# A fused attention and gated network block: the last head projected by tokens, the second norm by ScalarE, keys and loads in another order

## The diff under test

Keys: only the first sequence's four units are transposed among the heads, now at heads 13 to 16; the second sequence's four come between and behind the first two score steps, one of them copied by VectorE. Loads: the two first parts of `wo` come before the first `spread`, the others with `uv` before the second; each later `spread` is followed by two chunks of the network's weights. The last quarters of `uq_a`, `ukT` and the last half of `qr_a` are still issued behind `win_in[0]`. The low parts of the rope weights are made in 4 pieces, not 2. End of the attention: heads 0 to 14 are projected as before; the transposed residual `xT` is loaded and added to their sum by VectorE; the last head is projected by tokens, straight into the bank of rows, and `turn_back` adds the rest there. The second norm reads those rows in PSUM; for the first sequence ScalarE applies it with a scale and a shift that GpSimd makes. The first sequence's gate products come before the second sequence's transposes. The last chunk's hidden values are made one sequence at a time. In the diff below, lines that only declare semaphores, tiles and inputs are left out.

```diff
@@ -61,12 +61,12 @@
-UNIT_HEADS = (9, 10, 11, 12, 13, 14, 15, H)
+UNIT_HEADS = (13, 14, 15, H)
 TURNS = ((0, 5), (5, WIN))
 ...
-CHECKS = {0: (0,), 2: (1,), 4: (2,), 6: (3, 4), 8: (5,), 10: (6, 7), 12: (8, 9), 14: (10,)}
-ROUNDS = {1: (0,), 3: (1,), 5: (2,), 7: (3,), 9: (4, 5), 11: (6,), 13: (7, 8), 15: (9, 10)}
+CHECKS = {0: (0,), 2: (1, 2), 4: (3,), 6: (4, 5), 8: (6,), 10: (7, 8), 12: (9,), 14: (10,)}
+ROUNDS = {1: (0,), 3: (1,), 5: (2, 3), 7: (4,), 9: (5, 6), 11: (7,), 13: (8, 9), 15: (10,)}
@@ -75,12 +75,18 @@
-BACK_BANKS = ((2, 3), DOWN_BANK + 1)
-X1_BANKS = ((0, 1), (2, 4))
+ROW_BANKS = (4, 5)
+FLAG_BANK = 1
+X1_BANKS = ((0, 1), (2, 6))
 ...
 UQ_PARTS = 4
+QR_PARTS = 4
+QR_HIGHS = (1, 3, 7, 10)
+QR_LOWS = (2, 4, 8, 11)
+FFN_BETWEEN = {1: (0, 1), 2: (2, 3), 3: (4, 5)}
@@ -346,6 +357,10 @@
                     sp.dma_start(w[:, hs, :], a[name][:, hs, :]).then_inc(done[i], 16)
+                def load_out_heads(s):
+                    hs = slice(wo_heads(s)[0], wo_heads(s)[-1] + 1)
+                    sp.dma_start(wo[:, hs, :], a["wo"][:, hs, :]).then_inc(wo_in[s], 16)
@@ -375,33 +390,40 @@
-                for s in range(STEPS):
-                    hs = slice(wo_heads(s)[0], wo_heads(s)[-1] + 1)
-                    sp.dma_start(wo[:, hs, :], a["wo"][:, hs, :]).then_inc(wo_in[s], 16)
-                    spread(s)
+                for s in range(2):
+                    load_out_heads(s)
+                spread(0)
+                sp.wait_ge(win_in[1], 16)
+                for s in range(2, STEPS):
+                    load_out_heads(s)
                 load(uv[:, :, :], "uv", uv_in)
-                load(down_s[:, :], "down_s", ds_in)
+                spread(1)
                 sp.wait_ge(l_mm, H)
 ...
                     sp.wait_ge(mean_ok, s + 1)
-                for c in range(IC):
-                    if c == IC - 5:
-                        sp.wait_ge(key_mm, SEQS * UNITS)
-                        for s in range(STEPS):
-                            sp.wait_ge(gath[s], gathered(s))
+                for s in range(1, STEPS):
+                    if s > 1:
+                        spread(s)
+                    for c in FFN_BETWEEN.get(s, ()):
+                        load(ffn_raw[c][:, :], f"ffn_w{c}", ffn_in[c])
+                load(yT[:, :, :], "xT", xT_in)
+                sp.wait_ge(key_mm, SEQS * UNITS)
+                for s in range(STEPS):
+                    sp.wait_ge(gath[s], gathered(s))
+                for c in range(6, IC):
                     load(ffn_raw[c][:, :], f"ffn_w{c}", ffn_in[c])
+                load(down_s[:, :], "down_s", ds_in)
 ...
                     for c in range(IC):
-                        load(ffn_raw[c][:, :], f"ffn_w{c}", slow_in[c])
+                        load(ffn_raw[c][:, :], f"ffn_w{c}", slow_in)
+                        sp.wait_ge(slow_in, 16 * (c + 1))
                 for n, (s, cols) in enumerate(LAST_PARTS[:2]):
@@ -468,8 +490,11 @@
                     rotate(s)
-                for s in range(SEQS):
-                    root(1, s)
+                root(1, 0)
+                pool.wait_ge(rstd_ok, SEQS + 1)
+                pool.wait_ge(neg_ok, 1)
+                pool.tensor_tensor(shift[:, :], neg_mean[:, :], rstd[:, 0:1], ALU.mult).then_inc(shift_ok, 1)
+                root(1, 1)
@@ -497,7 +522,10 @@
-                    pe.wait_ge(norm_ok, SEQS * n + s + 1)
+                    if n and not s:
+                        pe.wait_ge(rows_ok, 1)
+                    else:
+                        pe.wait_ge(norm_ok, SEQS * n + s + (0 if n else 1))
                     for c in range(KC):
@@ -548,7 +576,8 @@
                         pe.wait_ge(qr_in[i // (H // 4)], 16)
-                        pe.wait_ge(qr_lo, i // (H // 4) + 1)
+                    if i % (H // 2 // QR_PARTS) == 0:
+                        pe.wait_ge(qr_lo, i // (H // 2 // QR_PARTS) + 1)
                     if i >= 2:
@@ -556,14 +585,16 @@
-                    part, offsets, b = key_unit(u)
+                    part, offsets, b = key_unit(s, u)
                     if u == 0:
 ...
                         pe.wait_ge(rot_ok, 2 * s + 2)
-                    if s * UNITS + u >= 2:
-                        pe.wait_ge(key_ok, s * UNITS + u - 1)
+                    if s == 0 and u >= 2:
+                        pe.wait_ge(key_ok, u - 1)
+                    if s == 1 and u == 2:
+                        pe.wait_ge(key_ok, UNITS)
                     for n, j in enumerate(offsets):
@@ -576,7 +607,11 @@
                         pe.wait_ge(l_ok, H)
-                    pe.wait_ge(key_ok, UNITS if (s + 1) * ST <= LQ else SEQS * UNITS)
+                    if (s + 1) * ST <= LQ:
+                        pe.wait_ge(key_ok, UNITS)
+                    else:
+                        pe.wait_ge(key_ok, SEQS * UNITS - 1)
+                        pe.wait_ge(key_dve, 1)
                     for g in range(SG):
@@ -640,28 +675,27 @@
                         last = pe.matmul(bank(4 + m), wo[:, h, m * P:(m + 1) * P], oh[h % 2][:, :],
-                                         start=(h == 0), stop=(h == H - 1), skip_group_check=True)
-                        if h == H - 1:
+                                         start=(h == 0), stop=(h == H - 2), skip_group_check=True)
+                        if h == H - 2:
                             last.then_inc(o_last, 1)
-                    if h < H - 1:
+                    if h < H - 2:
                         last.then_inc(o_mm, 1)
-                def turn_back():
+                def last_head_rows(s):
+                    if s == 0:
+                        pe.wait_ge(oh_dve, H // 2)
+                    pe.wait_ge(y_dve, s + 1)
+                    pe.matmul(ps[0:LQ, ROW_BANKS[s], :], oh[(H - 1) % 2][:, s * LQ:(s + 1) * LQ], wo[:, H - 1, :],
+                              start=True, stop=False, skip_group_check=True)
+                def turn_back(s):
                     for m in range(KC):
-                        if m == 1:
-                            pe.wait_ge(y_dve, 1)
-                        else:
-                            pe.wait_ge(y_act, max(m, 1))
-                        last = pe.transpose(ps[0:LQ, BACK_BANKS[0][m // 2], m % 2 * P:(m % 2 + 1) * P], yT[:, m, 0:LQ], ident)
-                        if m % 2:
-                            last.then_inc(back_mm, 1)
-                    pe.matmul(ps[0:LQ, BACK_BANKS[1], :], ident[0:LQ, 0:LQ], x[:, 1, :], start=True, stop=False,
-                              skip_group_check=True)
-                    for m in range(KC):
-                        last = pe.matmul(ps[0:LQ, BACK_BANKS[1], m * P:(m + 1) * P], yT[:, m, LQ:TOK], ident,
+                        pe.wait_ge(y_dve, m + 1)
+                        last = pe.matmul(ps[0:LQ, ROW_BANKS[s], m * P:(m + 1) * P], yT[:, m, s * LQ:(s + 1) * LQ], ident,
                                          start=False, stop=(m == KC - 1), skip_group_check=True)
-                    last.then_inc(back_mm, 1)
+                    last.then_inc(row_mm, 1)
@@ -670,15 +704,19 @@
                     if exact:
-                        pe.wait_ge(slow_in[c], 16)
+                        pe.wait_ge(slow_in, 16 * (c + 1))
                     if c >= LEAD:
 ...
                     for seqs, ks in (parts if c == 0 else [(slice(0, SEQS), range(KC))]):
+                        if c == 0 and seqs.start == 1 and ks[0] == 0:
+                            turn_norm(1, 1, x1n, X1_BANKS)
                         if c == 0:
                             pe.wait_ge(x1T_lo_ok, 2 * seqs.start + ks[0] // 2 + 1)
+                        elif c < LEAD:
+                            pe.wait_ge(x1_kept, c)
                         for which, done in ((0, g_mm), (1, u_mm)):
@@ -693,10 +731,8 @@
                     for s in range(SEQS):
-                        if c == 0 and s == 1:
-                            pe.wait_ge(x1_kept, 1)
                         for n, done in ((0, h_hi_ok), (1, h_lo_ok)):
-                            pe.wait_ge(done, c + 1)
+                            pe.wait_ge(done, c + s % len(hidden_pieces(c)) + 1)
                             last = pe.matmul(ps[0:LQ, DOWN_BANK + s, :],
@@ -762,7 +798,7 @@
                     if h in UNIT_HEADS:
-                        turn_keys(*divmod(UNIT_HEADS.index(h), UNITS))
+                        turn_keys(0, UNIT_HEADS.index(h))
                     if h == 1:
@@ -770,14 +806,17 @@
                 latent(H - 1)
-                turn_keys(*divmod(UNIT_HEADS.index(H), UNITS))
+                turn_keys(0, UNIT_HEADS.index(H))
                 scores(0)
+                turn_keys(1, 0)
                 scores(1)
+                for u in range(1, UNITS):
+                    turn_keys(1, u)
                 turn_probs(0)
 ...
                 turn_probs(1)
+                scores(3)
                 values(0)
-                scores(3)
                 scores(4)
@@ -790,15 +829,16 @@
                         head_out(h + 2)
```

(169 more changed lines are left out.)

## What the kernel has to compute

```
x1  = x  + attention(layernorm(x), context, seg)
out = x1 + ffn(layernorm(x1))

attention: c = context @ W_kvc                      # 361 x 128
           q = (layernorm(x) @ W_dq) @ W_uq         # 16 heads of 128
           qr = rope((layernorm(x) @ W_dq) @ W_qr)  # 16 heads of 64
           scores = (q . (c @ W_uk) + qr . rope(c @ W_kr)) / sqrt(192)
           token t sees only the 9 keys seg[t]-8 .. seg[t]
           out = (softmax(scores) . (c @ W_uv)) @ W_o
ffn:       silu(x @ gate.T * gate_s) * (x @ up.T * up_s) @ down.T * down_s   # 1408 wide
```

## Where the time went without the edit

| what | value |
|---|---|
| time, median of 3 runs | 138.65 us (138.24 to 139.71) |
| time of the profiled execution | 138.84 us |
| span of its slowest core, core 2 | 137.0 us |
| spans of the 8 cores | 131.8 to 137.0 us |
| mean granted TensorE clock of core 2 / of all | 0.981 / 0.978 to 0.998 |
| TensorE matmul busy | 125.0 us (91%) |
| VectorE / ScalarE / GpSimd busy | 77.3 / 60.6 / 23.7 us |
| TensorE busy, 36.4 to 50.4 us (14.0 us), granted clock 0.88 | 13.69 us |
| TensorE busy, 72.9 to 99.5 us (26.6 us; output projection) | 26.60 us |
| TensorE busy, 99.5 to 105.0 us (5.5 us; second norm) | 5.17 us |
| TensorE busy, 105.0 to 131.4 us (26.4 us; network) | 26.40 us |

### Profiler output for the unedited kernel

How to read it: one execution, slowest core, us unless ns; L and a number is a source line. 1 busy time by engine, 2 the same in 40 slices (tenths; PEclk the granted TensorE clock), 3 DMA queues, 4 the chain that set the end, 5 groups by cost and what they waited for, 6 DMA issues and landing times.

```text
span 137.0 us, 2221 instructions; the slowest of 8 cores (131.8 to 137.0 us)
## 1 busy us (share of the span) xinstructions
PE 125.0 (91%) x781; PEld 116.9 (85%) x781; DVE 77.3 (56%) x191; ACT 60.6 (44%) x124; POOL 23.7 (17%) x31
## 2 busy tenths in 40 slices
PE   6969999989399999799999999999999999999940
PEld 6959899789399989799998999999988989889820
DVE  0008572767325534786844333636786797867772
ACT  3010454647157770230556559599416543333300
POOL 8903109132399300000000000000011000000000
PEclk9999999999869999999999999999999999999997
DMA  3999999807988994899999999990000000000004
GB/s 86 197 315 291 313 133 329 260 34 190 274 169 295 258 266 113 249 287 314 276 323 312 313 319 350 335 416 32 0 2 2 0 0 5 0 0 0 0 5 124
DMA packets 8696, 24.62 MB, mean 180 GB/s; under 512 B 1114, under 2 KB 3140, under 8 KB 8420
## 3 DMA queue, kind: packets, MB, share of 16 engines
q1 hardware_dynamic: 7690, 21.44, 51.7%
q0 software_dynamic: 288, 1.55, 4.1%
q10 hardware_dynamic: 706, 1.46, 3.7%
HBM read 22.51 MB, written 1.02 MB: 172 GB/s over the span
## 4 chain that ended last, share of the span: by engine, by line
PE 66%; DMA 20%; DVE 6%; issue 2%; ACT 2%; POOLq 1%; POOL 0%; ACTq 0%; SPq 0%; DVEq 0%
PE ps L642 16%; PE ps L685 12%; DMA kv_table<-tab 9%; PE ps L700 7%; PE ps L587 7%; DMA windows_ctx<-ctxT_dram 6%; DMA windows<-kv_table,idx 5%; PE ps L614 4%; PE ps L634 4%; PE ps L480 3%; PE ps L569 3%; PE ps L602 2%; PE ps L546 2%; PE ps L539 2%; DVE x_rows L1250 1%
## 5 line engine op out<-in xcount | busy, mean ns | idle before, releaser
L642 PE MATMUL ps<-out_head,w_o 128*128 128x200 f32 x128 | 24.0, 333 | 0.0
L642 PEld LDWEIGHTS ps<-out_head,w_o 128*128 128x128 f32 x128 | 21.9, 190 | 0.2 <-issue 0.2
L685 PE MATMUL ps<-x_normT,ffn_hi 128*128 128x400 f32 (+1 forms) x96 | 17.9, 333 | 0.0
L685 PEld LDWEIGHTS ps<-x_normT,ffn_hi 128*128 128x128 f32 x96 | 16.4, 189 | 0.8
L844 ACT ACTIVATE low_halves<-ffn_raw 128x1536 bf16<-128x1536 uint16 x11 | 16.3, 1477 | 0.3
L1022 DVE TENSOR_REDUCE q_nope<-ps 128x200 f32<-128x400 f32 x16 | 9.1, 574 | 12.3 <-PE ps L539 12.2
L415 POOL TENSOR_TENSOR ln_rstd<-ln_var,ln_power 100x1 f32<-100x1 f32 x4 | 2.3, 582 | 62.4 <-DVE ln_var L992 62.4
L853 ACT ACTIVATE q_lat<-ps 128x200 f32<-128x200 f32 x16 | 8.0, 515 | 8.7 <-PE ps L546 8.7
L700 PE MATMUL ps<-ffn_hi,hidden_parts 128*100 128x512 f32 x44 | 11.7, 394 | 0.0
L1034 DVE CAST ffn_hi<-ffn_raw 128x1536 fp32r<-128x1536 f32 x11 | 10.2, 952 | 1.2 <-ACT low_halves L844 1.2
L496 PE MATMUL ps<-warm 128*128 128x200 f32 x38 | 9.5, 409 | 1.1 <-DVE warm L1171 1.1
(11 more groups left out here) (127 smaller groups left out, 221.1 us busy)
## 6 DMA issues: line engine op xcount, KB each, us to landing
ffn_raw<-ffn_w_dram SPq DMA_DIRECT2D x11, 768.0 KB, 18.6
w_o<-wo_dram SPq DMA_DIRECT2D x4, 768.0 KB, 7.1
windows_ctx<-ctxT_dram SPq DMA_DIRECT2D x4, 384.0 KB, 10.1
w_uq_a<-uq_a_dram SPq DMA_DIRECT2D x4, 256.0 KB, 13.6
w_ukT<-ukT_dram SPq DMA_DIRECT2D x4, 256.0 KB, 14.7
w_o<-wo_dram SPq DMA_DIRECT2D x1, 1024.0 KB, 7.4
w_uv<-uv_dram SPq DMA_DIRECT2D x1, 1024.0 KB, 7.7
gathered<-windows SPq DMA_DIRECT2D x24, 36.0 KB
```

Of the source, the lines that this page charges most:

```text
L642: last = pe.matmul(bank(4 + m), wo[:, h, m * P:(m + 1) * P], oh[h % 2][:, :], start=(h == 0), stop=(h == H - 1), skip_group_check=True)
L685: last = pe.matmul(ps[:, which * LEAD + c % LEAD, 2 * LQ * seqs.start:2 * LQ * seqs.stop], wt[:, at:at + P], rounded_or(exact, x1T[:, k, s ...
```

## Timing with the edit

The changed kernel took 155.34 us (median of 4 runs, 154.41 to 156.48), the kernel before 139.18 us on the same chip (138.24 to 139.96): a ratio of 1.118, 95% interval 1.104 to 1.131. It is slower by some 16 us, over ten times the forecast's +1.5 us.

The account below looks back on a forecast made before the run. TensorE, busy for 91% of the span, was taken to set the end, except where the first sequence's windows come late. Terms: -0.2 + 0.5 + 0.8 + 0.5 - 0.2 + 0.1 = +1.5 us, so 140.1 us, range 137.4 to 142.0.

Parts of the forecast that it names:

- -0.2 us, and 0.5 for the clock: At the heads: fifth rope product at 43.5 us, not 43.7, gaining 0.2; longer TensorE idle may keep clock low, costing 0.5.

## Review

### Why the prediction was wrong

The forecast was 140.1 us, slower by 1.5 us, in a range of 137.4 to 142.0 us. The direction was right; the time came out at 155.3 us.

**The main cause: six chunks of network weights were issued between the small copies that lay out the windows for the values (`gathered`), and the values' products waited for these copies.** With this load order alone put into the kernel before, it took 151.4 us, 12.9 us more. With the six chunks alone moved behind the last copy, the changed kernel fell from 155.3 to 140.9 us (144.6 in its next run). On the slowest core TensorE stood for 0.7, 4.5 and 3.0 us in front of the products of the last three steps; on the other seven the waits there add up to 5.8 to 7.6 us. It was granted 0.50 of its clock from 75.0 to 84.5 us, and 0.64 on average from there to 89.0 us, after it had stood still. The low clock cost 2.5 us on the last two steps' value products (4.95 us, and 2.47 before) and 1.8 us at the start of the projection, which took 26.3 us to the end of the 14th of the 16 heads and not 24.5.

**The failed step was the one that let the last step's copies, queued behind six chunks, hold the values for 0 to 2 us, and counted 0.1.** No sum stood behind the 0.1. It named the right chunks and the right products, but its size was off, 12.9 us measured, and standing behind the chunks in one queue is not what it takes: with the six chunks issued from ScalarE's queue the kernel took 156.3 us, as much as from SyncE's. With half of the chunks it took 147.4 us, about half of the loss.

A sum of bytes would not have shown it. From the landing of the windows (33.1 us) to the last copy, SyncE issues 0.8 MB of head weights, 4.2 of `wo`, 1.0 of `uv`, 0.9 of copies and 4.7 of chunks, 11.7 MB. The DMA engines moved 272 to 348 GB/s in that time, 289 on average, so by the mean the last byte lands at 73.6 us. TensorE, without its waits, would have wanted it at about 72.6 us (my estimate: it began to wait for the step before at 72.1, less the 0.7 us waited earlier, and 1.1 us for that step's products). That is 1 us late. The copies landed at 82.1 us, and two things make the difference. The last copy went out late: SyncE began to issue it 39.3 us behind the windows (72.4 us), and before it was 23.0 us behind them (59.4 us). And the end came at a trickle: it landed 9.0 us after it had been issued, while the DMA engines' mean share fell to 0.39, then to 0.09 and 0.07; through the last two TensorE waited. A share near 1/16 is what a single busy engine gives.

The other terms are measured on the changed kernel with the old load order (142.2 us), where no wait at the values covers them:

- *The wait for the windows only becomes one for the weights issued behind them: -0.2 us, and 0.5 for the clock.* Right in kind, too small in size. TensorE waited 2.5 and 2.2 us for them there, and reached the fifth rope product 8.6 us behind the windows, where the forecast had 7.1 and the kernel before 7.3: the loads took longer than the quickest of before, 7.4 us for the last quarter of `ukT`, and 6.0 before. The clock stood at 0.50 for 6.8 us (38.9 to 45.7), and for 3.4 us before. The first scores began at 51.2 us and not 50.4, although the windows landed at 33.8 us and not 36.4 on these two cores. With these weights issued ahead of the windows the kernel took 142.6 and 143.2 us, so nothing was won by that either.
- *The key units of the second sequence (transposes of their keys, moved out of the heads) fill a wait of 0.73 us and cost 0.8 us in the scores.* The number held: 22.6 us and 21.8 before. The wait for the probabilities is gone; a new one of 0.5 us, for VectorE's copy of a key unit, took part of its place.
- *Around the second norm the rows are ready 0.6 us sooner, the keep-warm products (on a tile `warm`, their result is not used) end near where they did, and interleaving the second sequence costs 0.5 us.* It was +1.8 us (15.0 and 13.2 us), and the rows were not sooner: VectorE took up the first sequence's rows 4.0 us behind the 14th head, as before. Its two adds of rows went, but four adds of the transposed sum came, behind a head copy and a rounding of 0.95 us, and TensorE waited 0.6 us for the first. The keep-warm products began 5.5 us behind that head and not 5.0, and took 2.2 us and not 1.9. The interleaving was under-priced: from the first gate product to the first `down` it took 6.3 us and not 4.7, since the second sequence's transposes and a wait of 0.66 us for its copies now stand between the gate products, where before the first sequence's gates covered these copies.
- *The split last chunk gives back 0.2 us.* The ten products at the end took 2.3 us, not 2.5: 0.1 us.

Without the load order, then, the slowest cores' spans show +3.3 us where the forecast's terms add up to +1.4.

In the changed kernel one more low clock appears on its slowest core: the 24 gate products from 121.8 us took 5.67 us at a granted 0.70, and 4.08 us on core 2 of the same execution, 1.6 us less. Three of its eight cores show it, and one of eight with the old load order; no core shows it there in the kernel before or with the load order alone. So it was seen only with the new norm, whose waits of 0.66 us stand in front of these products, and not on every core; why is open.

### What to carry to other kernels

Before a large load is moved ahead of small transfers that something waits for, add up the bytes issued up to the last of them, divide by the measured bandwidth, and compare with the moment of need. This gives only the earliest moment: here it said 73.6 us, and the copies landed at 82.1. With no reserve of several us, keep the large load behind. Another queue was no way out here (156.3 us). TensorE's idle time was paid twice here, 8.1 us as waits and 4.3 us at the lower clock behind them.

A wait that is removed is worth what the next one leaves: here the next weights were held by the same event as the windows.

### What the runs showed of the hardware

The trickle was not expected. For 3.0 us TensorE waited for copies while the DMA engines were busy for 0.09 and 0.07 of their time. Of the transfers' packets that the trace has as begun from 79 to 82 us, 45 are of 512 bytes, the rows of the copies, but 11 are of 3200 bytes, those of `xT`, and 4 of 6144 bytes, those of a chunk: the large loads were not through either. The changed kernel with the chunks last shows the copies by themselves (windows of core 6): from 56.0 to 66.2 us they kept 0.44 and 0.33 of the engines busy, at 86 and 72 GB/s, and the chunks behind them 1.00 at 305 GB/s.

```profile
56.00:62.90 6.90, 6.90 (x65) 6.90 (x63) 4.29 (x16) 1.46 (x4) 0.00 (x0) 1.00 0.44 86
62.90:66.20 3.30, 3.30 (x32) 3.24 (x31) 2.66 (x10) 1.27 (x3) 0.00 (x0) 1.00 0.33 72
66.20:72.00 5.80, 5.70 (x48) 5.29 (x46) 3.27 (x8) 3.16 (x8) 0.00 (x0) 1.00 1.00 305
```

The Trainium skill, "DMA: Bandwidth & Descriptors", section "Why a DMA increments its semaphore by 16 and not by 1", says that a copy runs on the largest number of engines up to 16 that divides the slowest dimension of both sides, the lowest-numbered ones. For a copy of 8 tokens into 72 partitions that would be 8 engines, an estimate by this rule, and they would carry all the copies besides their share of every chunk. The shares below one half agree; no run here shows which engines were behind, and copies spread over more engines were not tried.

The same page, section "Issuing engines are not separate DMA queues", says that transfers run on the same 16 engines whichever engine issues them. The run with the chunks in ScalarE's queue agrees: 156.3 us, and 155.3 from SyncE's.

SyncE itself was held up: in the changed kernel two chunks took it 3.70 us to issue and the six small copies behind them 7.47 us, and six such copies took 4.26 us in the kernel before. With the chunks in ScalarE's queue, 21 copies took 28.8 us on the slowest core and 20.9 us on the one without a wait. So the later copies also went out later, which is part of the cost.

TensorE's clock: it did nothing from 72.1 to 76.6 us; the granted clock was 0.50 (1.2 GHz) from 75.0 to 84.5 us, through 4.95 us of products with another idle time between, and 1.00 (2.4 GHz) again from 89.0 us.
